# Clears in pieces, quad evictions in runs of four, and a new order of steps in an embedding-interaction kernel

**Profile.** The page is one execution under the profiler, slowest core; times in us unless marked ns, Lnnn a source line. Parts: engine busy times, 40 slices in busy tenths (PEclk is TensorE's granted clock), DMA queues, the critical chain, the costliest instruction groups (busy, mean ns, idle before and its releaser), DMA issues.

```text
span 124.1 us, 2519 instructions
## 1 busy us (share of the span) xinstructions
PE 101.9 (82%) x1003; PEld 84.2 (68%) x1003; DVE 72.7 (59%) x144; ACT 71.8 (58%) x161; POOL 69.0 (56%) x71
## 2 busy tenths in 40 slices
PE   6919429999999999999792299957999969937992
PEld 2308127777787787888691199947998878926990
DVE  4068899777975977995008831892583423850112
ACT  4096920479788997756508911990599513982111
POOL 3887897788887788888787878787810000000000
PEclk9999985999999999999999657999999999999999
DMA  2699977627357111114992212121200000000000
GB/s 60 174 259 239 246 168 207 194 73 209 103 155 207 45 59 40 33 42 119 349 284 62 63 42 67 44 63 48 62 22 0 0 5 5 0 0 0 5 0 1
DMA packets 5561, 11.65 MB, mean 94 GB/s; under 512 B 1994, under 2 KB 3006, under 8 KB 5422
## 3 DMA queue, kind: packets, MB, share of 16 engines
q1 hardware_dynamic: 3482, 7.28, 20.8%
q0 software_dynamic: 2048, 4.20, 12.3%
q10 hardware_dynamic: 20, 0.02, 0.1%
HBM read 11.49 MB, written 0.00 MB: 93 GB/s over the span
## 4 chain that ended last, share of the span: by engine, by line
PE 70%; DVE 18%; ACT 8%; issue 3%; DVEq 0%
PE work_ps L359 16%; PE work_ps L361 15%; PE work_ps L379 14%; DVE pairs L510 9%; PE h_ps L416 5%; PE work_ps L347 4%; ACT pairs L510 4%; PE h_ps L430 4%; PE work_ps L390 3%; PE h_ps L390 3%; PE h_ps L435 2%; DVE embT L545 2%; DVE embT L497 2%; DVE pick L527 2%; DVE pairs L546 1%
## 5 line engine op out<-in xcount | busy, mean ns | idle before, releaser
L314 POOL DMA_INDIRECT emb<-in_tbl,idx x64 | 68.1, 1065 | 20.8 <-issue 18.9
L359 PE MATMUL work_ps<-pick,hi 125*128 125x512 f32 x80 | 33.3, 417 | 5.7 <-DVE lo L532 5.7
L510 DVE COPY pairs<-work_ps 27x128 f32<-27x128 f32 (+7 forms) x80 | 22.3, 279 | 22.7 <-PE work_ps L379 20.4
L527 DVE TENSOR_SCALAR pick<-idb,rowid 125x1024 fp32r<-125x1024 f32 x40 | 28.8, 759 | 10.5 <-PE work_ps L361 6.0
L497 ACT COPY embT<-work_ps 128x512 f32<-128x512 f32 x23 | 23.7, 1114 | 15.2 <-PE work_ps L361 15.2
L361 PE MATMUL work_ps<-pick,lo 125*128 125x512 f32 x80 | 32.1, 402 | 0.0
L510 ACT COPY pairs<-work_ps 27x128 f32<-27x128 f32 (+7 forms) x80 | 20.5, 256 | 19.0 <-PE work_ps L379 17.1
L359 PEld LDWEIGHTS work_ps<-pick,hi 125*128 125x128 f32 x80 | 15.7, 196 | 10.9 <-DVE lo L532 6.3
L379 PE MATMUL work_ps<-embT 128*59 128x54 f32 x512 | 16.9, 233 | 6.8 <-DVE embT L497 3.4
L379 PEld LDWEIGHTS work_ps<-embT 128*59 128x59 f32 x512 | 16.3, 149 | 7.8 <-DVE embT L497 3.8
L361 PEld LDWEIGHTS work_ps<-pick,lo 125*128 125x128 f32 x80 | 15.6, 195 | 3.0
(11 more groups left out here) (41 smaller groups left out, 56.1 us busy)
## 6 DMA issues: line engine op xcount, KB each, us to landing
raw<-in_tbl SPq DMA_DIRECT2D x9, 448.0 KB
emb<-in_tbl,idx POOLq DMA_INDIRECT x64, 2.9
w1p<-in_w_pairs SPq DMA_DIRECT2D x1, 1024.0 KB
w2s<-in_w SPq DMA_DIRECT2D x1, 512.0 KB
raw<-in_tbl SPq DMA_DIRECT2D x9, 52.0 KB
raw<-in_tbl SPq DMA_DIRECT2D x2, 224.0 KB
bot<-in_bottom SPq DMA_DIRECT2D x1, 256.0 KB, 9.3
w1b<-in_w_bottom SPq DMA_DIRECT2D x1, 256.0 KB
```

The source lines that it names most:

```text
L314: pool.indirect_dma_start(emb[:, t % 2, slot - FIRST_GATHERED, :], None, tables[f], bass.IndirectOffsetOnAxis(ap=idx[:, t, f:f + 1], axis= ...
L359: nc.tensor.matmul(acc, hi[:, k % SPLITS, chunk, :], pick[:, c, half, :], start=(c + half == 0), stop=False)
L510: copy(dst.rearrange("p g (k m) -> p g k m", k=BANKS), src.rearrange("p k m g -> p g k m")).then_inc(done, 1)
L527: nc.vector.tensor_scalar(pick[:, c], idb[:, k % IDBS], rowid[:, c:c + 1], None, ALU.is_equal).then_inc(s_pick, 1)
```

**Starting point.**

| what | us |
|---|---|
| time, median of three (lowest, highest) | 126.18 (125.20, 127.85) |
| the profiled execution's own time, and its span | 125.89, 124.1 |
| busy PE, DVE, ACT, POOL | 101.9, 72.7, 71.8, 69.0 |
| mean granted TensorE clock, whole span | 0.959 |
| granted clock, 71.5 to 77.2 us | 0.62 |
| gram products g0, g1, g2 on PE | 3.68, 5.66, 3.68 |
| g3 starts | 100.20 |

**Computes.**

```python
e = jnp.stack([tbl_f[ids[:, f]] for f in range(26)], axis=1)      # tables of 1000 to 125000 rows x 128
all_emb = jnp.concatenate([bottom[:, None, :], e], axis=1)        # 512 x 27 x 128
gram = jnp.einsum('bfd,bgd->bfg', all_emb, all_emb)
z = gram[:, TRIU_I, TRIU_J]                                       # 512 x 351
h = jnp.concatenate([z, bottom], axis=1)
h = jnp.maximum(h @ W_top1 + b_top1, 0.0)                         # 479 -> 512
h = jnp.maximum(h @ W_top2 + b_top2, 0.0)                         # 512 -> 256
y = h @ W_top3                                                    # 256 -> 1
```

**Modification.** Quad evictions write runs of four neighbouring slots for each sample instead of one slot after the other over all samples, and which engine makes them is named in a list. The clears of embT's padding and of `pairs` are cut into four pieces each and set between the one-hots of later tables. The weights of layer 1 are loaded in four chunks, one after each of four late tables; those of layer 2 after the first gram product. Of the zero matmuls at the start 4 stay ahead of the ids and 9 go behind them, and 16 are added between g0 and g1 (f0). In the order, q23 goes ahead of the first layer 1, a20 and a21 ahead of g3, and the last tile's layers 1 and 2 go ahead of the third tile's layers 2 and 3.

```diff
@@ -39,7 +39,8 @@
 IDBS = 3
 SPLITS = 3
 AHEAD = 2
-WARM = 13
+WARM = (4, 9)
+FILL = 16
 ONEHOT_TABLES = [f for f in range(NTAB) if VOCAB[f] == TROWS][:ONEHOT]
 GATHER_TABLES = [f for f in range(NTAB) if f not in ONEHOT_TABLES]
 
@@ -109,19 +110,23 @@
 
 ORDER = """
     o0 o1 q00 o2 q01 o3 q02 o4 r0 q03 o5 q10 o6 q11 o7 q12 o8 q13 o9
-    q20 g0 q21 q22 g1 a00 a01 a02 a03 q23 g2 b0 a10 a11 a12 a13 c0 q30 q31 b1
-    q32 q33 g3 a20 a21 a22 a23 c1 b2 c2
+    q20 g0 q21 f0 q22 g1 q23 a00 a01 a02 a03 g2 q30 q31 b0 a10 a11 a12 a13 q32 c0 b1
+    a20 q33 a21 g3 a22 a23 c1 z1 b2 z2 c2
 """
 
 
 def plan():
 
     steps = []
-    names = {"o": "onehot", "r": "bottom", "q": "quad", "g": "gram", "a": "layer1", "b": "layer2", "c": "layer3"}
+    names = {"o": "onehot", "r": "bottom", "q": "quad", "g": "gram", "a": "layer1", "b": "layer2", "c": "layer3", "f": "fill"}
+    ends = {"z1": "last_layer1", "z2": "last_layer2"}
     for word in ORDER.split():
+        if word in ends:
+            steps.append((ends[word], LAST, 0))
+            continue
         step = names[word[0]]
         steps.append((step, 0, int(word[1:])) if step == "onehot" else (step, int(word[1]), int(word[2:] or 0)))
-    return steps + [("last_layer1", LAST, 0), ("last_layer2", LAST, 0), ("last_layer3", LAST, 0)]
+    return steps + [("last_layer3", LAST, 0)]
 
 
 STEPS = plan()
@@ -132,7 +137,8 @@
 FIRST_FILL = max(n for n, (step, t, i) in enumerate(TURNS) if step == "onehot" or t == 0) + 1
 BANK = [(n + TURN_BANKS) % (TURN_BANKS + GRAM_BANKS) if n < FIRST_FILL else n % TURN_BANKS for n in range(len(TURNS))]
 BEFORE = [max((m for m in range(n) if BANK[m] == BANK[n]), default=None) for n in range(len(TURNS))]
-BY_DVE = [n >= FIRST_FILL and n % 2 == 0 for n in range(len(TURNS))]
+QUADS_BY_DVE = ("q20", "q22", "q30", "q32", "q33")
+BY_DVE = [step == "quad" and f"q{t}{i}" in QUADS_BY_DVE for step, t, i in TURNS]
 
 
 DVE_SAMPLES, ACT_SAMPLES = (0, 1), (2, 3)
@@ -285,10 +291,12 @@
                 load_table(sp, k)
                 if k == RAWS - 1:
                     sp.dma_start(bot[:], bottom.rearrange("(p t) d -> p t d", t=TILES)).then_inc(s_bottom, 16)
-            sp.wait_ge(s_turn, turn("onehot", 0, ONEHOT - 1))
-            sp.dma_start(w1p[:], w1_pairs).then_inc(s_w1, 16)
+            for c in range(PAIR_CHUNKS):
+                sp.wait_ge(s_turn, turn("onehot", 0, ONEHOT - PAIR_CHUNKS + c) + 1)
+                sp.dma_start(w1p[:, c], w1_pairs[:, c]).then_inc(s_w1, 16)
             sp.dma_start(w1b[:], w1_bottom).then_inc(s_w1, 16)
             sp.dma_start(b1s[:], b1).then_inc(s_w1, 16)
+            sp.wait_ge(s_gram, 1)
             sp.dma_start(w2s[:], w2.rearrange("(k p) n -> p k n", p=P)).then_inc(s_w2, 16)
             sp.dma_start(b2s[:], b2).then_inc(s_w2, 16)
             sp.dma_start(w3s[:], w3).then_inc(s_w2, 16)
@@ -367,7 +375,7 @@
             def gram(t):
                 wait_turns(pe, max(last_turn(t), FIRST_FILL - 1))
                 if t == 0:
-                    pe.wait_ge(s_pad, 1)
+                    pe.wait_ge(s_pad, TILES)
                 else:
                     pe.wait_ge(s_pairD, moved(DVE_SAMPLES, t))
                     pe.wait_ge(s_pairA, moved(ACT_SAMPLES, t))
@@ -394,7 +402,7 @@
             def layer1(t, n):
                 if n == 0:
                     if t == 0:
-                        pe.wait_ge(s_w1, 48)
+                        pe.wait_ge(s_w1, 16 * (PAIR_CHUNKS + 2))
                     pe.wait_ge(s_pairD, moved(DVE_SAMPLES, t + 1))
                     pe.wait_ge(s_pairA, moved(ACT_SAMPLES, t + 1))
                     if t:
@@ -425,9 +433,12 @@
                 last.then_inc(s_ymm, 1)
 
 
+            def fill(bank, times):
+                for _ in range(times):
+                    nc.tensor.matmul(bank.rearrange("p n b -> p (n b)"), zeros[:, 0:P], zeros[:], start=True, stop=True)
+
             pe.wait_ge(s_zeros, 1)
-            for _ in range(WARM):
-                nc.tensor.matmul(h1_ps[:, :, :].rearrange("p n b -> p (n b)"), zeros[:, 0:P], zeros[:], start=True, stop=True)
+            fill(work_ps[:, 0], WARM[0])
 
             def spread_ids(k):
                 if k >= 2:
@@ -438,6 +449,7 @@
             pe.wait_ge(s_idval, 1)
             for k in range(AHEAD):
                 spread_ids(k)
+            fill(work_ps[:, 0], WARM[1])
             pe.wait_ge(s_ident, 1)
             for step, t, i in STEPS:
                 if step == "bottom":
@@ -450,6 +462,8 @@
                     turn_quad(turn(step, t, i), t, i)
                 if step == "gram":
                     gram(t)
+                if step == "fill":
+                    fill(h2_ps[:, :, :], FILL)
                 if step == "layer1":
                     layer1(t, i)
                 if step == "layer2":
@@ -483,8 +497,8 @@
         def move_turned(copy, n, step, t, i, done):
             if step == "quad":
                 slots = quad_slots(i)
-                src = work_ps[:, BANK[n], 0:len(slots), :]
-                dst = embT[:, t * P:(t + 1) * P, slots[0]:slots[-1] + 1].rearrange("p b s -> p s b")
+                src = work_ps[:, BANK[n], 0:len(slots), :].rearrange("p s b -> p b s")
+                dst = embT[:, t * P:(t + 1) * P, slots[0]:slots[-1] + 1]
             else:
                 src = work_ps[:, BANK[n], :, :].rearrange("p a b -> p (a b)")
                 if step == "onehot":
@@ -542,13 +556,15 @@
             low_parts(0)
             low_parts(0, 1)
             one_hot(0, 2, CHUNKS // 2)
-            nc.vector.memset(embT[:, :, NF:SLOT], 0.0).then_inc(s_pad, 1)
-            nc.vector.memset(pairs[:], 0.0).then_inc(s_clear, 1)
             for step, t, i in STEPS:
                 if step == "onehot" and i + 1 < ONEHOT:
                     one_hot(i + 1, 0, 1)
                     low_parts(i + 1)
                     one_hot(i + 1, 1, CHUNKS // 2)
+                    if 2 <= i < 2 + TILES:
+                        nc.vector.memset(embT[:, (i - 2) * P:(i - 1) * P, NF:SLOT], 0.0).then_inc(s_pad, 1)
+                    if 4 <= i < 4 + PAIR_CHUNKS:
+                        nc.vector.memset(pairs[:, i - 4, :], 0.0).then_inc(s_clear, 1)
                 if step in ("bottom", "onehot", "quad"):
                     n = turn(step, t, i)
                     if BY_DVE[n]:
@@ -556,7 +572,7 @@
                         move_turned(nc.vector.tensor_copy, n, step, t, i, s_turnD)
                 if step == "gram":
                     if t == 0:
-                        dve.wait_ge(s_clear, 1)
+                        dve.wait_ge(s_clear, PAIR_CHUNKS)
                     dve.wait_ge(s_gram, t + 1)
                     move_pairs(dve, nc.vector.tensor_copy, t, DVE_SAMPLES, s_pairD)
                 if step == "last_layer1":
@@ -615,7 +631,7 @@
                         move_turned(nc.scalar.copy, n, step, t, i, s_turnA)
                 if step == "gram":
                     if t == 0:
-                        act.wait_ge(s_clear, 1)
+                        act.wait_ge(s_clear, PAIR_CHUNKS)
                     act.wait_ge(s_gram, t + 1)
                     move_pairs(act, nc.scalar.copy, t, ACT_SAMPLES, s_pairA)
                 if step == "layer1" and i == N1 - 1:
```

**After the run.** The edit saved 7.0% of the run time.

| | us |
|---|---|
| before, median (lowest, highest) | 126.52 (125.20, 127.85) |
| after, median (lowest, highest) | 118.56 (117.18, 120.43) |
| ratio, with its 95% interval | 0.930 (0.916 to 0.945) |
| span of the profiled execution, before and after | 124.1 and 115.4 |
| mean granted TensorE clock, before and after | 0.959 and 0.985 |

The account below looks back on a forecast made before the run. VectorE's clears were taken to hold the start, and gathers to bound the kernel after the one-hot part. Fourth gram product 4.5 us earlier, plus 2.5, less 0.5 for clock: 126.2 - 6.5 = 119.7 us, between 116.8 and 122.8.

Parts of the forecast that it names:

- The start: Start of the one-hot part: with clears spread, table two starts near 13 us, gaining about 4.5 us plus 1.8 us of clock.
- The waits and the weights: After the one-hot part: about 2 to 3 us of the 6 gained are given back waiting for two third-tile quads.
- a risk for the tables: Way to the other side: w1 chunks delay tables, with slower evictions and halved clock; about 127 us, slower 0.03.
- The gathers: Second half: gathers untouched by the change, last quad lands near 92 to 93 us, fourth gram product at 95 to 96.
- The middle: Second gram product: the fill keeps the clock up, near 3.7 us instead of 5.66, starting near 68 us.
- The evictions: Quad evictions: 1.03 to 1.09 us should fall to about 0.65 us, little of it on the path.
- The end: Last layers: last layer 1 starts right behind the pairs instead of 4.2 us later, saving some 2.5 us.
- The clock term: TensorE's waits: a clock dip there takes back 0.5 us in the sum.

**Why the prediction was right, and where its steps missed.**

The prediction was 119.7 us, between 116.8 and 122.8; the kernel took 118.56 us instead of 126.52. The total was right, in part by luck: two missed steps offset each other.

**The main cause.** TensorE reached the first gram product at 54.89 us instead of 61.44 us, 6.55 us of the 8.7 us that the span lost. Two parts of the change are needed for that. VectorE no longer spends 4 us on clearing memory ahead of the second of the ten tables that are picked by one-hot matmuls: with the clears put back whole in the changed kernel the first gram product started at 60.83 us and the kernel took 123.20 us. And the weights no longer arrive all at once when the third tile's first gathers do: with the clears in pieces and the zeros split but the weights as before, TensorE waited 3.14 us for these gathers and the kernel took 125.32 us; with the weights in chunks as well it took 122.25 us. How much of the 6.55 us one execution shows also depends on TensorE's clock in the first table, which differs between traces of the same instructions: the first gram product started at 54.89 to 57.10 us in four traces of kernels that are the same up to there.

**The start.** The step said that table two would start near 13 us at full clock, for about 4.5 plus 1.8 us. In the changed kernel it started at 12.80 us at full clock. The step laid this to the clears alone and said that the earlier ids help little. With the clears in pieces alone the first table ran at half clock, 0.63 us a matmul for 0.39, table two started at 17.00 us, and the kernel took 123.34 us, 2.9 us less than before. The clock in the first table is a separate matter, and no run shows that the split zeros bring it: with them it began at half clock in four traces of nine, without them in one of two.

**The waits and the weights.** The step gave 2 to 3 us of the start's gain back as waits for the gathers of two quads (a quad is the gathers of four tables for one tile). These waits were 0.65 and 0.93 us. The prediction named the chunks of the weights only as a risk for the tables; they were a gain of 3.1 us, on top of the clears and the zeros. Without them the wait for the first of these quads was the 3.14 us above, while the DMA engines were 94% busy. What the step missed is that the load of the weights was tied to the end of the one-hot part: before the change it starts 3.5 us ahead of that end, and it moves with it onto these gathers.

**The gathers.** The step said that the change does not touch them, that the last quad lands at 92 to 93 us, and that this sets the fourth gram product at 95 to 96 us. It failed: the last gather was issued at 86.62 us instead of 89.34 us, its quad had landed by 90.90 us, and the product started at 92.55 us. The change does touch the gathers: beside the whole clear of `pairs` one issue took 2.56 us instead of 0.95 us, and that 1.6 us is gone. The rest of the 2.7 us is within what traces differ by: in two others of kernels with the same start and all gathers the last one was issued at 85.86 and 88.86 us. Nor do the gathers set the fourth product any more: with four of them left out and the later ones issued about 3 us earlier still, the time was the same, 118.48 us. What spaces the gram products is the chain on TensorE and the moves: 3.7 us of product and 6.18 us of moves for each of the first two, and 17.4 us of products, layers and transposes, almost without a break, before the fourth. The chain of waits in the page puts 43% of the span on the gathers; it follows the release that came last, by little, and the experiment says what that is worth.

**The middle.** The step had the second gram product at 3.7 us instead of 5.66; it took 3.68 us. Without the 16 zero matmuls between the first two products it took 5.10 us and the kernel 120.53 us. The second, third and fourth products were forecast at 68, 79 and 95.7 us and started at 64.97, 75.18 and 92.55 us, each 3 to 4 us earlier, as follows from the two steps above. From the second to the third the kernel gained 2.77 us: 2.0 us are the clock in the second product, and the rest is the last quad of the third tile, which now stands ahead of the first layer 1, so that its eviction no longer holds the third product up (2.23 us of idle time before, 1.52 us of wait for its gathers now).

**The evictions.** Expected at about 0.65 us each, with little on the path; they take 0.71 us instead of 1.03 to 1.09, and between the first and the fourth gram product the old form costs 0.3 us. With the old form the kernel took 119.92 us, a difference within the scatter of the two kernels.

**The end.** The step gave 2.5 us to the new order and 0.5 us to a clock dip in all waits. Against the old order of the last two tiles' layers, with all else changed, the new one is worth 2.05 us in the one trace of the old order, but the stretch from the fourth gram product to the end shrank only from 23.90 to 22.85 us. The clock term was the mis-sized one: behind 3.33 us of idle time the last layer 1 took 5.36 us instead of 3.74, 1.6 us. With zeros in that idle time it took 3.74 us again; in four other traces with this idle time the clock fell too, and cost 1.6 to 2.9 us. The step also left out that two pieces of layer 1 moved ahead of the fourth product lengthen the way to it, from 15.71 to 17.37 us. From the third product to the end the kernel takes 40.22 us and the one before took 39.61 us, so in these two traces the reordered end brought nothing once the clock is paid. So the sum had the fourth product about 3 us too late (95.7 for 92.55 us) and the gain behind it 1 us too large (2.0 for 1.05 us), and its total came within 1.2 us of the median.

**What to carry to other kernels.**

When work ahead of a phase is shortened, look at what is triggered by the end of that phase: a bulk load hung on it moves with it and can fall on the very transfers that the next phase now needs sooner. Zero matmuls in a wait that something else sets cost nothing here and can keep TensorE's clock for what follows; count each idle stretch of 3 to 4.5 us before long matmul runs as a possible loss of 1.4 to 2.9 us, as in the traces here. Work moved ahead of a synchronising step shortens what comes behind it and lengthens what comes before: add both up. A chain of waits that names one engine for half the span is a candidate and not a verdict when two chains end together: take a little off that engine and time it.

**What the runs showed of the hardware.**

**The clock.** The granted clock stands at one of two levels, 1.2 and 2.4 GHz (0.50 and 1.00 in the windows); matmuls of 512 columns start 0.43 us apart at the lower and 0.23 us apart at the higher in the timelines. It fell behind idle stretches of 3.3 us (ahead of the last layer 1), 4.2 us and 4.5 us, and in the kernel before within two of 2.26 and 2.50 us that only four transposes part, so that the second gram product ran at the lower level; behind one of 3.14 us it did not, and the gram product after it took 3.68 us. At the start the spacing is the better witness: in the changed kernel's trace the loads of the zero matmuls start at 4.56, 4.99 and 5.41 us, 0.43 us apart, where the profile shows a granted clock of 1.00. The Trainium skill, page "TensorE: Matmul & The Clock Gate", section "Wait — 56ns, not 53.3ns?", gives 426.7 ns and 215.7 ns for the same width; the lower level agrees, the fp32r matmuls here stand some 12 ns further apart at the higher (16 of them from 12.80 us on, 0.228 us apart).

**Runs of four.** A copy of 128x512 from PSUM to embT took 1.05 us with every element 128 bytes from the next and 0.71 us in runs of four elements, though PSUM is then read at a stride of 512 bytes. The two kernels' pages have VectorE's copies as

```profile
L497 DVE COPY embT<-work_ps 128x512 f32<-128x512 f32 x4 | 4.2, 1048 | 3.7 <-PE work_ps L347 3.6
...
L511 DVE COPY embT<-work_ps 128x512 f32<-128x512 f32 x5 | 3.6, 713 | 8.9 <-PE work_ps L355 8.8
```

before and after, and ScalarE's copies of quads behind the first gram product take 0.71 us too. The Trainium skill, page "SBUF — State Buffer", section "Door 1: The DMA port swizzle", says that SBUF has lines of 16 bytes and that each access that goes on to a new line pays for it, four fp32 to a line; the two times agree in direction.

**Gathers beside a clear.** One gather's issue took 2.56 us on GpSimd, where 0.95 us is usual, while VectorE cleared 128x2048 of `pairs`, in both traces in which that clear was whole:

```profile
13.25 2.56 POOL L322 DMA_INDIRECT emb<-in_tbl,idx  x1 [0.30 <-issue]
```

That is from the changed kernel with whole clears, whose clear ran from 12.69 us. The issues that began while the padding of embT was cleared whole, ahead of it in both traces, took 0.94 to 0.95 us, and with the clears in pieces no issue took longer than 1.69 us. The Trainium skill, page "SBUF — State Buffer", section "Who interferes with whom", says that a VectorE instruction with at most one SBUF input, outside the two-port modes, does not contend with GpSimd. The whole clear has no input, and these two traces do not fit that; which mode it ran in they do not show.
